# Relation attention over 16 graphs: what each engine does one step later

### Which function is being tuned?

```python
e_struct = jnp.einsum('bid,bjd,rd->bijr', hidden, hidden, a_rel)
tenc = jax.lax.stop_gradient(jnp.cos(A_interval[..., None] * time_w))
e_time = jnp.einsum('bijt,rt->bijr', tenc, t_rel)
e = jax.nn.leaky_relu(e_struct + e_time, negative_slope=0.2)
idx = jnp.clip(adj - 1, 0, 4)[..., None]
sel = jnp.take_along_axis(e, idx, axis=-1)[..., 0]
alpha = jnp.where((adj >= 1) & (adj <= 5), sel, NEG)
alpha = jax.nn.softmax(alpha, axis=-1)
gnn = jnp.einsum('bij,bjd->bid', alpha, hidden)
...
x = _layernorm(x + gnn, axis=-1)
```

### Which lines change?

The operations stay as they are. ScalarE makes the steep scores of tile q + 11 first in step q (before: of tile q + 12, last), and scales the output of tile q - 2 (before: q - 1) after the exponentials and ahead of the high parts of x. VectorE inverts the row sum of tile q - 2 first, takes the low parts of x one step later, makes the leaky scores of tile q + 11 ahead of lowering the probabilities of tile q, and masks tile q + 2 last (before: tile q + 1, first). Statistics, the normaliser and GpSimd's addition and application of the norm come one step later, GpSimd's masks and their transposes one step earlier. One more step is drained at the end.

```diff
--- before.py
+++ after.py
@@ -61,16 +61,16 @@
 PREP = 14
 SCORES = 12
 ROWS_LOADED = 10
-ADJ_LOADED = 6
+ADJ_LOADED = 7
 SPLIT = 7
-CONVERTED = 3
-TURNED = 2
+CONVERTED = 4
+TURNED = 3
 
 ADJ_SLOTS = 4
 BITS_SLOTS = 4
 MASK_SLOTS = 2
 
-APPLIED = [(), (), (), (), (0, 1, 2), (3, 4, 5), (6, 7), ()]
+APPLIED = [(), (), (), (), (), (0, 1, 2), (3, 4, 5), (6, 7)]
 
 LAST_PARTS = [(0, 6), (6, 8)]
 POOL_APPLIES = [(4, 5), (6,)]
@@ -411,13 +411,14 @@
                     g = q - q % TILES - TILES + c
                     if present(g, loop):
                         apply_norm(g, loop)
-                if present(q - 1, loop):
-                    add_x(q - 1, loop)
+                if present(q - 2, loop):
+                    add_x(q - 2, loop)
 
             steps(pool, step, -PREP, ALL)
+            step(ALL, None)
             for c in POOL_APPLIES[0]:
                 apply_norm(ALL - TILES + c, None)
-            step(ALL, None)
+            step(ALL + 1, None)
             for c in POOL_APPLIES[1]:
                 apply_norm(ALL - TILES + c, None, part=1)
 
@@ -480,21 +481,21 @@
                                    scale=rstd[:, 1, c:c + 1]).then_inc(applied_by_act, 1)
 
             def step(q, loop):
+                if q == -SCORES:
+                    act.wait_ge(angles_ready, 1)
+                    act.activation(phase[:, 1, :], phase[:, 0, :], ACT.Sin).then_inc(cosines_ready, 1)
+                if q == -SCORES + 1:
+                    act.wait_ge(c_ready, 1)
+                if present(q - 1 + SCORES, loop):
+                    steep_scores(q - 1 + SCORES, loop)
                 if present(q, loop):
                     raise_pT(q, loop)
                 if present(q + 1, loop):
                     exponentials(q + 1, loop)
+                if present(q - 2, loop):
+                    scale_o(q - 2, loop)
                 if q % 2 == 0 and present(q + PREP, loop):
                     raise_xT(q + PREP, loop)
-                if present(q - 1, loop):
-                    scale_o(q - 1, loop)
-                if q == -SCORES - 1:
-                    act.wait_ge(angles_ready, 1)
-                    act.activation(phase[:, 1, :], phase[:, 0, :], ACT.Sin).then_inc(cosines_ready, 1)
-                if q == -SCORES:
-                    act.wait_ge(c_ready, 1)
-                if present(q + SCORES, loop):
-                    steep_scores(q + SCORES, loop)
 
             def general():
                 with act.Fori(0, B) as b:
@@ -635,7 +637,7 @@
 
             def normaliser(q, place, loop):
 
-                k = (q % TILES - 2) * PLACES + place
+                k = (q % TILES - 3) * PLACES + place
                 n = q // TILES - 1
                 if not 0 <= k <= NEWTON_OPS or not present(n * TILES, loop) or n == B - 1:
                     return
@@ -678,37 +680,37 @@
                 dve.tensor_tensor(all_good[:], all_good[:], good[:], ALU.min).then_inc(good_step, 1)
 
             def step(q, loop):
-                if present(q + 1, loop):
-                    mask_scores(q + 1, loop)
+                if present(q - 2, loop):
+                    invert(q - 2, loop)
                 normaliser(q, 0, loop)
-                if present(q, loop):
-                    lower_pT(q, loop)
+                if present(q - 3, loop):
+                    row_stats(q - 3, loop)
                 normaliser(q, 1, loop)
-                if q % 2 == 0 and present(q + PREP, loop):
-                    lower_xT(q + PREP, loop)
-                normaliser(q, 2, loop)
-                if present(q - 2, loop):
-                    row_stats(q - 2, loop)
-                normaliser(q, 3, loop)
-                if q % TILES == 4 and present(q + 4, loop):
+                if q % TILES == 5 and present(q + 3, loop):
                     column_maximum(q // TILES + 1, loop)
                 if q % TILES == 6 and present(q + 2, loop):
                     batch_maximum(q // TILES + 1, loop)
-                normaliser(q, 4, loop)
-                if present(q - 2, loop):
-                    row_moments(q - 2, loop)
-                normaliser(q, 5, loop)
                 if q % TILES == 4 and present(q - 4 - TILES, loop):
                     check_batch(q // TILES - 1, loop)
-                if q == -SCORES - 1:
+                normaliser(q, 2, loop)
+                if q % 2 == 1 and present(q - 1 + PREP, loop):
+                    lower_xT(q - 1 + PREP, loop)
+                normaliser(q, 3, loop)
+                if present(q - 3, loop):
+                    row_moments(q - 3, loop)
+                normaliser(q, 4, loop)
+                if q == -SCORES:
                     angles()
-                if q == -SCORES:
+                if q == -SCORES + 1:
                     time_terms()
-                if present(q - 1, loop):
-                    invert(q - 1, loop)
+                if present(q - 1 + SCORES, loop):
+                    leaky_scores(q - 1 + SCORES, loop)
+                normaliser(q, 5, loop)
+                if present(q, loop):
+                    lower_pT(q, loop)
                 normaliser(q, 6, loop)
-                if present(q + SCORES, loop):
-                    leaky_scores(q + SCORES, loop)
+                if present(q + 2, loop):
+                    mask_scores(q + 2, loop)
 
             def find_suspects():
                 check_batch(B - 1, None)
@@ -767,10 +769,11 @@
 
             parameters()
             steps(dve, step, -PREP, ALL)
+            step(ALL, None)
             normaliser_of_last(0)
-            step(ALL, None)
+            step(ALL + 1, None)
             find_suspects()
-            step(ALL + 1, None)
+            step(ALL + 2, None)
             normaliser_of_last(1)
             dve.wait_ge(suspects_summed, 1)
             dve.tensor_copy(flag[:], ps_small[0:1, 0:1]).then_inc(flag_ready, 1)
```

### Where does the old version spend its time?

How to read it: one execution, slowest core, us unless ns; L and a number is a source line. 1 busy time by engine, 2 the same in 40 slices (tenths; PEclk the granted TensorE clock), 3 DMA queues, 4 the chain that set the end, 5 groups by cost and what they waited for, 6 DMA issues and landing times.

```text
span 868.8 us, 18386 instructions
## 1 busy us (share of the span) xinstructions
PE 738.5 (85%) x5396; PEld 681.8 (78%) x5396; DVE 630.3 (73%) x1589; ACT 518.5 (60%) x889; POOL 561.1 (65%) x642
## 2 busy tenths in 40 slices
PE   4779898889879898798998889888898898889694
PEld 3679787879778798787888778787887788788583
DVE  3567787787767777577776777767776777778675
ACT  3576566666656565566666566556565666565553
POOL 1516668585756857558585576847757477577952
PEclk9989999999999999999999999999999999999898
DMA  2765648466464746648465374745738466374612
GB/s 77 226 196 140 167 131 225 131 188 168 129 183 139 210 127 173 169 129 221 133 182 154 118 211 141 208 128 138 204 128 214 120 171 181 118 192 137 183 42 75
DMA packets 149755, 136.98 MB, mean 158 GB/s; under 512 B 84160, under 2 KB 133312, under 8 KB 149696
## 3 DMA queue, kind: packets, MB, share of 16 engines
q1 hardware_dynamic: 147968, 136.35, 56.1%
q10 hardware_dynamic: 1728, 0.01, 0.1%
HBM read 100.67 MB, written 16.78 MB: 135 GB/s over the span
## 4 chain that ended last, share of the span: by engine, by line
DVE 32%; issue 21%; PE 21%; ACT 14%; POOL 8%; DVEq 1%; ACTq 1%; DMA 0%; POOLq 0%
PE ps_o L832 12%; DVE probs L583 9%; DVE pT_lo L588 8%; ACT leaky L472 6%; PE ps_scores L812 4%; DVE ax_lo L597 4%; ACT ax_hi L444 3%; PE ps_sT L797 3%; DVE stats L630 3%; DVE xT_lo L594 2%; POOL bits L383 2%; ACT xT_hi L442 2%; POOL x_hi L389 2%; POOL x_lo L391 2%; DVE leaky L610 2%
## 5 line engine op out<-in xcount | busy, mean ns | idle before, releaser
L832 PE MATMUL ps_o<-x_hi,pT_hi 128*128 128x258 f32 x1024 | 307.0, 300 | 3.7 <-POOL x_lo L391 3.4
L832 PE MATMUL ps_o<-x_hi,pT_lo 128*128 128x258 f32 x1024 | 296.5, 290 | 0.0
L832 PE MATMUL ps_o<-x_lo,pT_hi 128*128 128x258 f32 x1024 | 296.1, 289 | 0.0
L396 POOL TENSOR_TENSOR y<-y,x_rows 128x256 f32<-128x256 f32 x128 | 95.4, 746 | 258.1 <-ACT y L463 252.3
L463 ACT ACTIVATE y<-ps_o,inv 128x256 f32<-128x256 f32 x128 | 60.8, 475 | 244.9 <-DVE inv L626 244.9
L832 PEld LDWEIGHTS ps_o<-x_hi,pT_hi 128*128 128x128 f32 x1024 | 201.7, 197 | 6.4 <-POOL x_lo L391 4.2
L832 PEld LDWEIGHTS ps_o<-x_lo,pT_hi 128*128 128x128 f32 x1024 | 202.3, 198 | 0.3
L832 PEld LDWEIGHTS ps_o<-x_hi,pT_lo 128*128 128x128 f32 x1024 | 200.8, 196 | 0.0
L588 DVE TENSOR_TENSOR pT_lo<-probs,pT_hi 128x1024 fp32r<-128x1024 f32 x128 | 183.1, 1431 | 8.0 <-ACT pT_hi L436 7.8
L391 POOL TENSOR_TENSOR x_lo<-x_rows,x_hi 128x256 fp32r<-128x256 f32 x128 | 159.9, 1249 | 10.7
L812 PE MATMUL ps_scores<-xT_hi,ax_hi 128*128 128x384 f32 (+2 forms) x384 | 137.6, 358 | 31.3 <-DVE maxes L610 27.9
(11 more groups left out here) (70 smaller groups left out, 1025.4 us busy)
## 6 DMA issues: line engine op xcount, KB each, us to landing
adj_rows<-in_adj_dram SPq DMA_DIRECT2D x128, 512.0 KB, 3.5
x_prep<-in_x_dram SPq DMA_DIRECT2D x64, 256.0 KB, 2.9
x_rows<-in_x_dram SPq DMA_DIRECT2D x64, 256.0 KB, 3.3
out_dram<-y SPq DMA_DIRECT2D x30, 512.0 KB, 3.6
maskT<-bits SPq DMA_TRANSPOSE x128, 3.3
out_dram<-y SPq DMA_DIRECT2D x1, 768.0 KB, 3.7
out_dram<-y SPq DMA_DIRECT2D x1, 256.0 KB, 4.1
a_cols<-in_L_gnn_a_rel_dram ACTq DMA_DIRECT2D x2, 2.5 KB, 3.6
```

Source lines behind the costliest of these rows:

```text
L396: pool.tensor_tensor(y[:, q // TILES % 2, q % TILES, :], y[:, q // TILES % 2, q % TILES, :], x_rows[:, q % PAIR, :], ALU.add).then_inc(y_r ...
L832: last = pe.matmul(ps_o[:, q % 2, 0:DS], left[:, q % 2, a, :], right[:, half, a, :], start=(a == 0 and m == 0), stop=(a == TILES - 1 and m ...
```

### How long did it take before?

| | before |
|---|---|
| median of 3 runs | 869.02 us (868.73 to 870.65) |
| profiled execution | 870.63 us, span 868.8 us |
| TensorE matmul busy | 738.5 us (85%) |
| VectorE busy | 630.3 us (73%) |
| GpSimd busy | 561.1 us (65%) |
| ScalarE busy | 518.5 us (60%) |
| chain that ended last | VectorE 32%, issue 21%, TensorE 21%, ScalarE 14%, GpSimd 8% |

### Did it help?

New time over old: 0.8651, so faster.

The changed kernel takes 752.43 us (median of 4 runs, 750.33 to 752.88) against 868.88 us for the kernel before (now the median of 4 runs): a ratio of 0.8651, with a 95% interval of 0.8631 to 0.8671. That is 116 us less, where 58 us were forecast. The profiled span is 750.9 us, 117.9 us under the 868.8 us of before.

A forecast was written before the change was run, and what follows sets the result against it. The prediction took TensorE as the limit once the ring's waits mostly went, with at most 93 us to save. It summed 869 - 61 + 3 = 811 us, with a range of 785 to 843 us.

The forecast's parts named there:

- this ring: Inside one step: VectorE inverts the row sum, ScalarE scales, then makes steep scores VectorE needs at once; leaky scores wait 96.3 us in 560.
- the low parts of x: VectorE's wait for the high parts of x, 22.2 us in 560, 2.1 us a batch, counted in the ring and mostly to go.
- ready masks: VectorE masks two tiles ahead, so masks stand ready for ScalarE's exponentials; no size of its own was given.
- TensorE becomes the limit: In the steady middle VectorE then has 11.4 us less idle a batch, far more than needed, so TensorE sets the limit.
- the saving is at most TensorE's 93 us: TensorE's waits for exponentials (39.4 us) and stored score groups (20.7 us): 5.8 us a batch, 93 us over 16 batches, cap the saving.
- two thirds of the cap: Of TensorE's 93 us of waits about two thirds, 61 us, were counted on as the saving.
- the overlap of VectorE with GpSimd: VectorE and GpSimd overlap more after the change, one reason to count on only 61 of 93 us; not sized separately.
- ScalarE's raising of the probabilities: ScalarE's raise, 1.06 us, now stands behind the steep scores, one reason to count on only 61 of 93 us.
- The 3 us allowed for the deeper pipeline: At the kernel's ends the deeper pipeline costs about half a step more, 3 us.
- The period of a batch: In the steady middle a batch of eight tiles takes about 54 us, with TensorE busy for 46 to 48 of them.
- a raise that delays the attending product: Lowering waits each step for the whole 1.06 us raise: 128 steps cost 136 us more, about 912 us; slower had chance 0.09.

### Why the prediction had the cause but only half of the gain

**The main cause, shown.** ScalarE's output scaling stood ahead of the steep scores and waited for VectorE's reciprocal of the same tile. So VectorE, ScalarE and VectorE again ran one after the other in every step: in 560 us of the kernel before the scaling waited 167.1 us for the reciprocal and the leaky scores 96.3 us for the steep scores, and TensorE, which needs what VectorE and ScalarE make next, stood still behind them for 39.4 and 20.7 us. With nothing but the scaling taken one tile later (and GpSimd's addition with it) the kernel took 789.13 us against 870.57. With the scaling merely exchanged with the steep scores in the same step, it took 810.81 us, and the leaky scores' wait, in 500 us, fell from 86.0 to 7.7 us. The prediction named this ring and was right in it. It counted the low parts of x, waiting 22.2 us in 560 for the high parts, as part of the ring, and there it was wrong: in 500 us that wait was 19.7 us before, 45.7 us with the scaling alone later, 5.0 us with the mask alone earlier and 2.2 us with both.

**The masks, the second cause.** The prediction counted ready masks only as a help. Masking the scores one tile earlier saved 12.7 us alone (857.91 us), with the leaky scores' wait as it was; on top of the later scaling it saved 43.1 us (789.13 to 746.05 us). With the scaling alone the exponentials waited 144.6 us in 500 for masked scores, with both moves 2.6 us. These two moves are the whole gain: without any other part of the change the kernel took 746.05 us, the whole change takes 752.43 us.

**TensorE becomes the limit.** That was right: TensorE is busy 94% of the span, and ScalarE's steep scores wait 190.5 us for its products, where they waited 18.1 us.

**The step that failed: "the saving is at most TensorE's 93 us".** The cap took two of TensorE's waits as all that could be saved, and its busy time as fixed. Even with all of it saved the kernel could not have come under 779 us (869 - 93 + 3). The span fell by 117.9 us. TensorE's idle time went from 868.8 - 738.5 = 130.3 us to 750.9 - 704.9 = 46.0 us, which is 84.3 us; its busy time, for the same 5396 matmuls, fell by 33.6 us. Most of those 33.6 us is, by the estimate below, the clock. Two stretches of the kernel before (bounds and length, the busy time of TensorE's matmuls and weight loads, VectorE, ScalarE and GpSimd, granted clock, DMA share, GB/s):

```profile
462.00:464.50 2.50, 0.49 (x3) 0.17 (x1) 2.23 (x2) 1.25 (x2) 0.00 (x0) 1.00 0.33 133
465.00:468.00 3.00, 3.00 (x17) 3.00 (x16) 2.04 (x6) 0.79 (x3) 0.00 (x0) 0.50 0.48 111
```

In the second stretch, behind 2.04 us of idle time, the granted clock was 0.50. Two matmuls of the attending product then stood 0.22 us apart (465.16 and 465.38 us) where they had stood 0.12 us apart at a granted clock of 1.00 (459.72 and 459.84 us). The clock fell so ten times between 200 and 760 us, each time for 3.4 us, and was 1.00 in between. The gaps beside the falls, and three like them without a fall:

| TensorE's gap ended at, us | length, us | waited for | granted clock |
|---|---|---|---|
| 246.98 | 2.45 | exponentials | 0.50 from 247 to 249 us |
| 301.01 | 2.46 | exponentials | 0.50 from 302 to 304 us |
| 352.14 | 2.45 | exponentials | 0.50 from 353 to 355 us |
| 405.83 | 2.47 | exponentials | 0.50 from 407 to 410 us |
| 442.61 and 444.46 | 1.10 and 0.52 | maxima, no visible wait | 0.50 from 445 to 447 us |
| 464.53 | 2.04 | exponentials | 0.50 from 465 to 468 us |
| 569.32 | 2.25 | exponentials | 0.50 from 571 to 574 us |
| 615.23 | 2.46 | exponentials | 0.50 from 616 to 618 us |
| 666.33 | 2.44 | exponentials | 0.50 from 667 to 669 us |
| 720.03 | 2.45 | exponentials | 0.50 from 721 to 724 us |
| 391.49 and 393.34 | 1.10 and 0.52 | maxima, no visible wait | no fall, 1.00 from 393 to 400 us |
| 510.45 | 2.47 | exponentials | no fall, 1.00 from 510 to 516 us |
| 561.57 | 2.47 | exponentials | no fall, 1.00 from 561 to 568 us |

The falls began between 0.5 us before and 1.5 us after the end of the gap beside them. A gap of 2.44 to 2.47 us came in nearly every batch, nine times in all, and a fall stands beside seven of them, as the one that ended at 405.83 us, where the leaky scores had waited 1.23 us for ScalarE just before. The gaps of 2.04 and 2.25 us came after VectorE had stood without a visible wait. The pair of gaps in the fifth row came ten times between 200 and 750 us, with 1.04 to 1.11 and 0.51 to 0.54 us, and once with a fall. So the length alone did not tell here whether one came. Before the change the mean granted clock was 0.964, so by estimate (1 - 0.964) x 868.8 = 31 us of full-speed time were withheld; after, it was 0.988, and 9 us, nearly all of it at the ends (0.97 in the first 51 us, 0.85 in the last 48.9). That is 22 us of the 33.6; from 51 to 702 us after the change the clock is 1.00. The other 11 us of busy time were not separated. The kernel before did not lose these 31 us one for one: its seven later runs had mean clocks of 0.961 to 0.972, and the one that took least, 869.14 us, had 0.961. So in that kernel the stretches at 0.50 seem to have filled time in which TensorE would else have waited: they were slack like the idle time, and a cap had to hold both. A run that changes the clock alone was not made.

**The second step that was off: two thirds of the cap.** The prediction took only 61 of the 93 us, for other waits, the overlap of VectorE with GpSimd, and ScalarE's raising of the probabilities, which "now" stands behind the steep scores. Idle time fell by 84.3 us, so of the 32 us taken off 9 were due. The raise stood behind the steep scores before as well (steep scores at 441.50, raise at 442.11 us), since this part of the change only renumbers the steps. VectorE's busy time rose by 8.7 us and GpSimd's by 21.2, to 85% and 78% of a shorter span; that this cost nothing was not tried.

**The ends and the period.** The 3 us allowed for the deeper pipeline were not separated. The period of a batch was taken as 54 us and is 52.4 us, which by the same sum makes the cap 90 instead of 93 us.

**The other side, a raise that delays the attending product (912 us).** It did not come: TensorE's waits for the lowered probabilities were 0.5 us in 540. The raise had kept its place in ScalarE's order: VectorE's lowering waited 7.8 us for it in the whole kernel before and 3.6 us after.

### What carries over to other kernels?

Write each engine's order as a ring and compare rings, not step numbers: here a dozen shifted lines came down to two moves, an output scaling that no longer stood between a neighbour's result and its user, and a mask made one tile ahead. When an engine waits inside a step for a result that another made in that same step, put a lag of one tile between them, and then look at once for the next wait that this uncovers, as the second move was worth 12.7 us before the first and 43.1 us after it. When the matmul engine's idle time is to go, look at its granted clock as well before its busy time is taken as fixed in a cap: here the busy time fell by 33.6 us for the same 5396 matmuls, by estimate 22 us of it with the stretches at 0.50.

### What did the runs show of the hardware?

- TensorE's granted clock fell to 0.50 ten times between 200 and 760 us of the kernel before, each time for 3.4 us, beside gaps of TensorE (the table of the section on why has them). Nine of the ten gaps were 2.04 to 2.47 us long, but two of 2.47 us had no fall. Such a fall is by estimate 3.4 x (1 - 0.50) = 1.7 us of full-speed time, and the mean clock of a 54 us stretch with one was 0.97. After the change, between 160 and 700 us, TensorE's longest gap was 1.0 us, and the clock stayed at 1.00. The two lines are of the changed kernel round a gap of 0.64 us, the columns as in the stretches of the kernel before:

```profile
398.00:401.00 3.00, 2.36 (x18) 2.15 (x17) 2.14 (x6) 2.10 (x6) 2.92 (x5) 1.00 0.99 320
401.00:404.00 3.00, 3.00 (x26) 2.94 (x26) 2.87 (x5) 2.37 (x4) 2.92 (x3) 1.00 1.16 253
```

- VectorE stood for about 3 us without a wait that the profile shows once in two batches, as often as the loop comes round (five times from 200 to 760 us, 2.8 to 3.3 us each). In the kernel before it fell ahead of the masked scores; twice of the five times TensorE then had a gap of over 2 us (2.04 and 2.25) and its granted clock fell to 0.50. With both moves and nothing else it fell ahead of the lowered probabilities (2.6 to 3.4 us); in the changed kernel three stands of 1.7 to 1.8 us ahead of the reciprocal are left. The cause was not tried. The timeline before:

```profile
462.12 1.09 DVE L583 TENSOR_TENSOR probs<-leaky,maskT 128x896 f32<-128x896 f32 x1 [2.78 <-issue]
...
464.53 0.32 PE L797 MATMUL ps_sT<-ident,leaky 128*128 128x128 f32 x1 [2.04 <-ACT probs L455]
```

- A small operation of VectorE grew without any change of its own: the 128x128 multiply done once a batch took 0.29 us before and 0.66 us after (medians of 16). At 335.24 and 440.06 us of the kernel before GpSimd was idle beside it (busy 0.00 of 0.29 us); at 337.88 and 426.24 us of the changed one GpSimd was busy all the while (0.66 of 0.66 us, 0.67 of 0.67 us). But with the two moves alone it took 0.29 us at 603.01 us with GpSimd busy for 0.21 us of it, so a busy GpSimd does not make it slow in every case; the reason was not tried.
